# A two-layer graph network with experts: item groups of an edge pass, and gate scores computed for sets of tiles

## What was changed

In the attention stage the 220 items are now one group of 4 and 27 of 8. With no short groups at the end, their steps are all placed by one formula, the small vectors `pq` and `V` get six buffers, and TensorE waits for a rescaling before it overwrites the scores' bank.

In the stage of the third layer the gate is computed for sets of 8, 8, 6 and 3 tiles. The transposed gate weights (64 columns) are now the stationary operand and the tiles of `own` move; one half of a set goes to output partitions 0 to 63, the other to 64 to 127. One sigmoid for each half follows, then transposes back (one for two tiles), and VectorE reads the scores from PSUM, three tiles a step. Two double buffers of PSUM become single ones.

```diff
-GI = (4,) + (8,) * 26 + (4, 4)
+GI = (4,) + (8,) * 27
@@ phase_gat
     def step_of(g, k):
-        return GS[g] - 6 + k if GI[g - 1] == max(GI) else min(GS[g] - 3 + k, GS[g] - 1)
+        return min(GS[g] - min(6, GI[g - 1] - 1) + k, GS[g] - 1)
...
-        pq = p.sb("pq", [1, 5, LV])
-        V = p.sb("V", [1, 5, LV])
+        pq = p.sb("pq", [1, 6, LV])
+        V = p.sb("V", [1, 6, LV])
...
                 if i == GS[g]:
                     t.wait_ge(od, g + 1)
                     wait(t, tr, g)
+                    wait(t, scl, g - 2)
@@ phase_sage
+GSET = (8, 8, 6, 3)
+    step_of = {i: n for n, tiles in gates.items() for i in tiles}
+    first = [sum(GSET[:j]) for j in range(len(GSET))]
+    done_at = [step_of[first[j] + k - 1] + 1 for j, k in enumerate(GSET)]
+    lanes = [(range(f, f + (k + 1) // 2), range(f + (k + 1) // 2, f + k)) for f, k in zip(first, GSET)]
+    tops_at = {}
+    for j, k in enumerate(GSET):
+        for i in range(k):
+            tops_at.setdefault(done_at[j] + 2 + i // 3, []).append((j, first[j] + i))
...
-        psG = [p.ps(f"psG{u}", [P, D]) for u in range(2)]
+        psG = [p.ps("psG0", [P, D])] * 2
+        psQ = [p.ps("psQ0", [P, D])] * 2
...
@@ scalar
-                    if i:
-                        c.wait_ge(gp, i)
-                        nc.scalar.activation(sc[:, i - 1, :], psG[(i - 1) % 2][:, 0:E1], ACT.Sigmoid).then_inc(scd, 1)
+                for j, at in enumerate(done_at):
+                    if n == at:
+                        c.wait_ge(gp, j + 1)
+                        wait(c, back, j - 1)
+                        for r, tiles in enumerate(lanes[j]):
+                            rows, w_ = slice(r * E1, (r + 1) * E1), len(tiles) * P
+                            ins = nc.scalar.activation(scT[rows, j % 2, 0:w_], psG[j % 2][rows, 0:w_], ACT.Sigmoid)
+                        ins.then_inc(scd, 1)
@@ tensor
-            def gate(i):
-                t.wait_ge(cn, i + 1)
+            def gate(j):
+                t.wait_ge(cn, first[j] + GSET[j])
                 t.wait_ge(gc, 1)
-                wait(t, scd, i - 1)
+                wait(t, scd, j)
                 for kt in range(KT):
-                    ins = tens.matmul(psG[i % 2][:, 0:E1], own[:, i, kt * P:(kt + 1) * P], gT[:, kt, :],
-                                      start=(kt == 0), stop=(kt == KT - 1))
+                    for r, tiles in enumerate(lanes[j]):
+                        ins = tens.matmul(psG[j % 2][r * E1:(r + 1) * E1, 0:len(tiles) * P], gT[:, kt, :],
+                                          own[:, tiles[0]:tiles[-1] + 1, kt * P:(kt + 1) * P],
+                                          start=(kt == 0), stop=(kt == KT - 1))
                 ins.then_inc(gp, 1)
-            for n in range(STEPS):
+            def turn_back(j):
+                t.wait_ge(scd, j + 1)
+                wait(t, found, first[j])
+                for k in range(len(lanes[j][0])):
+                    rows = 2 * E1 if k < len(lanes[j][1]) else E1
+                    ins = tens.transpose(psQ[j % 2][:, k * P:k * P + rows], scT[0:rows, j % 2, k * P:(k + 1) * P],
+                                         K.ident[0:rows, 0:rows])
+                ins.then_inc(back, 1)
+
+            for n in range(STEPS + 3):
...
-                    if i:
-                        gate(i - 1)
-            gate(NT - 1)
+                for j, at in enumerate(done_at):
+                    if n == at:
+                        gate(j)
+                    if n == at + 1:
+                        turn_back(j)
@@ vector
+            def scores(j, i):
+                r = 0 if i in lanes[j][0] else 1
+                o = (i - lanes[j][r][0]) * P + r * E1
+                return psQ[j % 2][:, o:o + E1]
+
+            def tops(tiles):
+                for j, i in tiles:
+                    v.wait_ge(back, j + 1)
+                    vv.max(top[:, i, :], scores(j, i)).then_inc(topped, 1)
+                for j, i in tiles:
+                    v.wait_ge(topped, i + 1)
+                    vv.max_index(tix[:, i, :], top[:, i, :], scores(j, i)).then_inc(found, 1)
...
-                for i in gates.get(n - 3, ()):
-                    tops(i)
+                tops(tops_at.get(n, ()))
```

More of the change, by code:

```diff
@@ L822, in phase_gat @@
         b = p.block(K.counted)
-        vb = lambda g: 2 if g == 0 else g % 2 + (3 if GI[g] < max(GI) else 0)
+        small = [g for g in range(NG) if GI[g] < max(GI)]
+        vb = lambda g: 2 + small.index(g) if g in small else g % 2
         fwd = lambda T: slice(0, H0 * T)
@@ L1861 @@
 assert sum(GRP) == NT
+GSET = (8, 8, 6, 3)
+assert sum(GSET) == NT
 def phase_sage(nc, K, a, acc, own, xmid, tab3, ys, s13, s2, top, tix):
@@ L1892, in phase_sage @@
         xn = p.sb("xn", [P, NB, D])
-        sc = p.sb("sc", [P, NT, E1])
+        scT = p.sb("scT", [2 * E1, 2, KT * P])
         mv = p.sb("mv", [P, NT, 2])
@@ L1926, in phase_sage @@
         scd = p.sem("scd")
+        back = p.sem("back")
         topped = p.sem("topped")
+        found = p.sem("found")
         b = p.block(K.counted)
@@ L1965, in _ @@
             c.wait_ge(ready, 1)
-            for n in range(STEPS + 1):
+            for n in range(STEPS + 2):
                 u = n % 2
@@ L1988, in _ @@
                                              bias=eps[:]).then_inc(rooted, 1)
-            c.wait_ge(gp, NT)
-            nc.scalar.activation(sc[:, NT - 1, :], psG[(NT - 1) % 2][:, 0:E1], ACT.Sigmoid).then_inc(scd, 1)
         @b.tensor
@@ L2038, in _ @@
             ch = Chain(v, vch)
[L2040 to L2047, removed]
+            def scores(j, i):
[9 more added lines that the diff above has]
+                    vv.max_index(tix[:, i, :], top[:, i, :], scores(j, i)).then_inc(found, 1)
+            for n in range(STEPS + 6):
                 m = n - 2
@@ L2077, in _ @@
                         ch(ins)
-                for i in gates.get(n - 3, ()):
-                    tops(i)
-            v.wait_ge(topped, NT)
-            vv.max_index(tix[:, NT - 1, :], top[:, NT - 1, :], sc[:, NT - 1, :])
+                tops(tops_at.get(n, ()))
+            v.wait_ge(found, NT)
 NSH = NT // 2
```

## The program it belongs to

```python
x = x + _L0_gnn_ref(_layernorm(x), edge_index, ...)   # segment softmax and segment sum, 8 heads
x = x + _L0_ffn_ref(_layernorm(x)[None], ...)[0]
x = x + _L1_gnn_ref(_layernorm(x), edge_index, ...)
x = x + _L1_ffn_ref(_layernorm(x)[None], ...)[0]

# L0_gnn, per head
s = leaky_relu(Wx[v_tgt] @ a_w[h, :d] + Wx[v_src] @ a_w[h, d:] + a_b[h], 0.2)
alpha = _segment_softmax(s, v_tgt, n)
outs.append(segment_sum(alpha[:, None] * Wx[v_src], v_tgt, num_segments=n))

# L1_gnn
mean = agg / jnp.maximum(deg, 1.0)[:, None]
h = mean @ W_l + b + x @ W_r
return h * sigmoid(h)

# L1_ffn: the gate, E = 64, K = 2
logits = xf @ gate_w.T
scores = jax.nn.sigmoid(logits)
top_scores, top_idx = jax.lax.top_k(scores, K)
```

## The kernel as it stood

| | before |
|---|---|
| time, median of 3 runs | 2406.57 us (2400.95 to 2412.14) |
| profiled execution: time, span | 2401.78 us, 2400.0 us |
| PE (TensorE) busy | 2023.5 us, 84% |
| DVE (VectorE) busy | 1421.4 us, 59% |
| ACT (ScalarE) busy | 1023.2 us, 43% |
| POOL (GpSimd) busy | 1022.6 us, 43% |
| mean granted clock of TensorE | 0.939 |

### One profiled run, no edit

The page is one execution under the profiler, slowest core; times in us unless marked ns, Lnnn a source line. Parts: engine busy times, 40 slices in busy tenths (PEclk is TensorE's granted clock), DMA queues, the critical chain, the costliest instruction groups (busy, mean ns, idle before and its releaser), DMA issues. The chain is left out here.

```text
span 2400.0 us, 35975 instructions
## 1 busy us (share of the span) xinstructions
PE 2023.5 (84%) x8826; PEld 1294.8 (54%) x8826; DVE 1421.4 (59%) x3018; ACT 1023.2 (43%) x3240; POOL 1022.6 (43%) x1046
## 2 busy tenths in 40 slices
PE   5957888888886725259999999899899999999998
PEld 4745666666665213124433444356446888888544
DVE  6647889889887762466666656576752222222343
ACT  2325777777775503456666656345001111111000
POOL 1037777777771404257777777300001111111331
PEclk9978999999998858679999999998999999999999
DMA  5658888888872734777777777775315999999652
GB/s 147 124 171 239 244 245 245 243 237 245 244 229 68 281 107 101 192 248 223 224 224 224 223 224 223 248 273 180 114 62 189 366 363 365 368 365 363 222 210 89
DMA packets 276391, 537.33 MB, mean 224 GB/s; under 512 B 43555, under 2 KB 121995, under 8 KB 276035
## 3 DMA queue, kind: packets, MB, share of 16 engines
q0 software_dynamic: 80544, 261.97, 37.5%
q1 hardware_dynamic: 177219, 240.65, 29.6%
q10 hardware_dynamic: 18464, 32.84, 4.1%
HBM read 449.56 MB, written 86.57 MB: 223 GB/s over the span
## 5 line engine op out<-in xcount | busy, mean ns | idle before, releaser
L851 POOL DMA_INDIRECT g_G<-tab,src_of_item x440 | 441.2, 1003 | 176.9 <-issue 108.5
L915 PE MATMUL g_psA<-g_G,g_oh 128*128 128x261 f32 x1760 | 445.2, 399 | 63.4 <-DVE g_G L1065 50.7
L1220 PE MATMUL g_psA<-g_G,g_oh 128*128 x832 | 384.4, 607 | 80.9 <-SPq L1176 69.8
L1160 POOL DMA_INDIRECT g_G<-tab,src_of_tile x392 | 371.2, 947 | 165.9 <-issue 81.1
L972 ACT ACTIVATE g_G<-g_G 128x64 f32<-128x64 f32 x1760 | 425.2, 336 | 0.0
L1263 DVE TENSOR_TENSOR acc<-acc,g_psA 128x512 f32 x416 | 285.6, 687 | 186.0 <-PE g_psA L1220 142.4
L915 PEld LDWEIGHTS g_psA<-g_G,g_oh 128*128 128x128 f32 x1760 | 327.1, 195 | 126.7 <-DVE g_G L1065 63.2
L1220 PEld LDWEIGHTS g_psA<-g_G,g_oh 128*128 128x128 f32 x832 | 147.4, 190 | 295.0 <-issue 293.7
L2392 PE MATMUL mo_bank<-mo_xT,mo_w 128*128 128x128 f32 x2304 | 269.1, 275 | 0.2 <-ACT mo_xT L2429 0.2
L2392 PEld LDWEIGHTS mo_bank<-mo_xT,mo_w 128*128 128x128 f32 x2304 | 263.0, 192 | 1.0 <-ACT mo_xT L2429 0.5
L2295 POOL DMA_INDIRECT mo_g<-tab,mo_slot x72 | 68.1, 946 | 456.8 <-PE mo_bank L2382 325.0
(11 more groups left out here) (422 smaller groups left out, 2581.2 us busy)
## 6 DMA issues: line engine op xcount, KB each, us to landing
mo_w<-in_L_ffn_w SPq DMA_DIRECT2D x216, 512.0 KB, 8.2
ys<-mo_y ACTq DMA_DIRECT2D x72, 256.0 KB, 5.6
g_ot<-reld SPq DMA_DIRECT2D x26, 512.0 KB, 6.0
ys<-sg_zeros SPq DMA_DIRECT2D x24, 512.0 KB, 4.3
g_G<-tab,src_of_item POOLq DMA_INDIRECT x440
g_pen<-pend SPq DMA_DIRECT2D x208, 32.0 KB
tab<-fi_row SPq DMA_DIRECT2D x25, 261.0 KB, 2.7
xmid<-at_x SPq DMA_DIRECT2D x25, 256.0 KB, 5.2
```

Source lines behind the costliest of these rows:

```text
L851: q.indirect_dma_start(G[:, j % RING, :], None, tab0, bass.IndirectOffsetOnAxis(K.src[:, j:j + 1], 0)).then_inc(gs[g % 3], 16)
L915: ins = tens.matmul(psA[u][:, f, 0:HW], oh[:, n % OR, h, :], G[:, r + h, f * HW:(f + 1) * HW], start=(h == 0), stop=(h == SUP - 1))
L1160: g.indirect_dma_start(G[:, (j + 1) % MR, :], None, table, bass.IndirectOffsetOnAxis(K.src1[:, j:j + 1], 0)).then_inc(got[j % MR], 16)
L1220: tens.matmul(psA[n % MB][:], oh[:, n % MO, :], G[:, ds(tile1 % MR, 1), :].rearrange("p o d -> p (o d)"), start=True, stop=True).then_inc( ...
```

## On the chip

Run time went down by 0.62%.

| | before | changed |
|---|---|---|
| time, median | 2406.57 us (2400.95 to 2412.14) | 2390.38 us (2387.47 to 2397.78) |
| ratio, 95% interval | | 0.9938 (0.9926 to 0.9950) |
| profiled execution, span | 2400.0 us | 2387.8 us |
| mean granted clock of TensorE | 0.939 | 0.941 |

By the medians the change takes 16.2 us off, by the ratio 14.9 us (12.0 to 17.8).

The account below looks back on a forecast made before the run. Engines and group-weight chains were taken to pace the attention stage's end, TensorE the third layer's middle. 2406.6 less 9 (attention) and 4 (third layer, net) gave 2393.6, forecast as 2394 us, range 2385 to 2404.

Parts of the forecast that it names:

- The end of the attention stage: Last items of the attention stage: one full group ends with the last add at about 760 us, 9 us off.
- eight items run through at about 2.0 us: Last full group of the attention stage: 743.2 + 8 x 2.0 gives 759.2 us, the last add about 760.
- The third layer's middle: Where TensorE binds: 17 steps lose a gate of about 1.0 us, two sets come in; 7 us gained, halves at once.
- VectorE's limit: Third layer's middle: VectorE, near its own limit, and bursts in the queue give back a part of the gain.
- The fork I left open: Third layer's middle: two sets with transposes back cost 8.4 us if halves run at once, 15.6 if they take turns.
- The third layer's tail: At a granted clock of 0.57, sets three and four cost some 3 us more than the single gates did.
- the burst of six tiles: Set three, in the third layer's tail at a granted clock of 0.57: a burst of about 5 us.
- The strongest way to end slower: Third layer: halves take turns, middle bursts become 7 us and double in the tail; 2410 us or more; slower had 0.07.

## Afterwards

### Why the prediction was right

I forecast 2394 us and the changed kernel measured 2390.38, down from 2406.57, or 14.9 us by the ratio. Direction and range held. In part that is luck: by the stages' lengths I had taken 9 us off the attention stage and 4 off the third layer, and 9.2 and 6.5 went, but in the third layer one term was too good by 1.5 us and another too bad by 4. The gain has two main causes: the attention stage no longer ends with a chain squeezed into four items, which gave 9 us, and the gate's matmuls run on two halves of TensorE's columns at once, which with the shorter tail gave 6.5.

- **The end of the attention stage: forecast 9 us, measured 9.2.** From the last gather to the last sum the kernel before took 45.9 us and the changed one 36.7; with the attention part alone it took 36.8. The step "eight items run through at about 2.0 us" held: they are 64 matmul records in 14.60 us, 1.8 us an item. From the eight items' first factors to the last sum I forecast 17.6 us instead of 26.6 and it was 15.6; but these factors came 1.8 us later behind the last gather than before, which brought the sum back to the forecast. What delayed them stays open.
- **What the short groups had cost.** Two things in about equal parts. At the last short group TensorE waited 1.5 and 2.3 us for the chain and came out of it at a granted clock of 0.52, near 1.2 GHz: eight records took 3.82 us instead of 2.03. With filler matmuls in those waits, and nothing else changed, the clock stayed at 1.00, and the stretch took 41.6 us, 4.3 less (the kernel 3.4 less by its ratio). The other 4.9 us fit the hole that the chain leaves in TensorE's items: 4.7 us from one item's end to the next one's start, 4.8 us with fillers, and none in the changed kernel.
- **It isn't the place at the end.** Behind the prediction stood the belief that a short group costs next to nothing while the gathers are under way. With the pair of short groups in the middle the kernel took 2409.91 us, and with four groups of six there 2405.99 us, where the groups of eight alone gave 2396.74. The gathers, at 1.25 us each from start to start, need 20 us for the 16 tiles of a group of eight, and such a group takes 19.5 us at best, so there is only 0.5 us of slack. In the middle a group of four took 20.7 and 18.8 us and groups of six 17.7 to 20.2 us, about as long as groups of eight (20.9 on average): the chain fills the group, however few items it has. All three groupings with 29 groups were slow (the one before the change with 2406.57 us), and no run had 29 groups without short ones. So whether one says that there was a group too many or that its chain had too few items, these runs do not tell the two apart.
- **The third layer's middle: forecast a gain of 7 us, measured 5.5.** I took off 1.0 us in each of 17 steps, put back 8.4 us for two sets with their transposes, and allowed 1.6 us for VectorE and for bursts in the queue. A step in fact went from 5.16 to 4.31 us, because the timeline's 1.0 us of a gate overlaps its neighbours, and only 16 gates lay ahead of the last product: 13.5 us, not 17. The sets and one round of transposes put back 7.8 us. That makes 5.7 us and leaves nothing for VectorE's limit. The fork I left open, halves at once or in turn, was settled: eight records on one half take 3.65 us and sixteen on both also 3.65, and with one half alone the kernel took 2401.17 us. The Trainium skill says the same in "TensorEngine Tiling (Array Packing)", section "Key Properties": separate tiles of the array can load weights and multiply in parallel. This case's traces agree, with those two durations. With the third layer's part of the change alone, both halves in use, the kernel took 2401.54 us against 2406.93.
- **The third layer's tail: forecast a loss of 3 us, measured a gain of 1.** This term had the wrong sign. I set the burst of six tiles at 5 us by the old tail's clock, 0.57. The changed tail ran at 0.80, and in a second execution at 0.75; the burst took 3.23 and 3.87 us, the last set 1.94. I also left out that in the old tail each tile waited for the gate of the one before, 2.45 us a tile: the last five tiles took 9.8 us from first to last copy and now take 7.2. That pays for the longer serial end, 6.6 us instead of 4.0. The gain of 1 us itself is no larger than the scatter: the tail took 27.2 to 29.8 us in five kernels with the old gates, and 27.2 to 27.8 in three executions with the new ones. What is shown is that the loss of 3 us did not come.
- **The strongest way to end slower did not come up.** It needed the halves to take turns. Even with the order of the matmuls changed so that they should, the kernel took 2394.17 us and a set 5.42 us, because the second half's first matmuls still overlapped the first half's last.

What else stays open: the two parts alone sum to 11 us by their ratios, to 15.6 by their medians and to 15.7 by the stages' lengths, and the intervals do not tell these apart.

### What to carry to other kernels

Where a chain across engines is threaded between work items and made once a group, a short group costs nearly as much as a full one: here four, six and eight items all took 18 to 24 us in the middle of the stage. So make few and equal groups, none shorter than the chain. At the end the price of a short one is the wait and then, if TensorE idled, the matmuls behind it at the lower clock. A matrix product with 64 outputs can be turned so that its small operand is stationary and two blocks of data stream at once on separate halves of the columns. Matmuls of the two halves should alternate: issued in turn a set took 5.42 us instead of 3.65, and on one half alone the form lost 9.8 us in the stage up to the last product against both. Read the tail of a stage by its chain per tile, not by the busy time of what is added to it.

### What the runs showed that I had not expected

- Matmuls of the two column halves overlap even when all of one half's are issued before the other's: 5.42 us for 16 records, between 3.65 (alternating) and 7.3 (twice a single half's 3.65); the kernel took 2394.17 us.
- Filler matmuls of 0.8 to 2.5 us in TensorE's waits held its granted clock at 1.00 through a stretch that had 0.52, and were worth 4.3 us where the stage was waiting for TensorE. In the third layer's tail they raised the clock from 0.80 to 1.00 and changed the kernel's time by nothing that could be measured.
- Both ways of having short groups in the middle cost the gathers 9 to 10 us (585.5 and 584.1 us instead of 575.0; the other kernels had 572.7 to 577.9), as much as the old end had cost behind them. The trace with 585.5 is of that kernel's slowest execution.
